# Flamingo block on 8 cores: PSUM scratch for small VectorE results, context loads alone on the SyncE queue, first two heads straight from SBUF, 48-row score matmuls, first chunk in halves

## The chip, the cores and the metric

One Trainium2 chip, all 8 cores. Every core runs the same program on its own 128 of the 1024 rows of x and on a full copy of the context. There is no exchange between cores. The time is the device time in microseconds of the slowest core; of the kernel before it is 329.58 us in the median of 3 runs (329.54 to 331.03). Engines are called PE (TensorE), DVE (VectorE), ACT (ScalarE), POOL (GpSimd) and SP (SyncE, which here only issues DMAs).

## The reference, cut to what matters

```python
x = x + tanh(g_xattn) * attention(layernorm(x), ctx)      # x: 4 x 256 x 256, ctx: 4 x 1601 x 256
x = x + tanh(g_ffn)   * moe(layernorm(x))                 # 64 experts, top 8, and a shared one

# attention, 16 heads of 16; all 4 * 1601 = 6404 context rows are keys for all 1024 queries
q = x @ Wq + bq;  k, v = split(ctx @ Wkv + bkv)
q, k = fq_sym(q / 4, axis=-1), fq_sym(k, axis=-1)   # scale max|.|/127 over the 16 of a head, round
v = fq_sym(v, axis=keys)                            # one scale for each of the 256 columns
a = softmax(q @ k.T);  a = round(a / (max a / 255)) * (max a / 255)
out = (a @ v) @ Wp + bp
```

Everything is float32. Since the scale of v needs all keys, v is rounded only when the last chunk has been projected.

## The kernel before, in words

Each core computes k and v for all 6404 keys itself. The kernel has three stages: the **projections** (to about 131 us), the **attention** over 16 heads (to about 258 us), and **output projection and experts**.

*Projections.* The context comes transposed (256 features over 2 x 128 partitions) in 13 chunks of 512 columns (`KC`), the last of 260. A chunk c goes this way. SP loads it into one of two buffers `ctxc` (`load`, 512 KB). ACT rounds it to the high half of a two-part float32 (`split_high`, L518, to `ctx_hi`); DVE and POOL subtract that for the low half, one of the two feature blocks each (`split_low`, L944 and L420, to `ctx_lo`). PE projects keys (`project_k`: for each of 4 tiles of 128 keys six products and a bias matmul, L684, into `pk`) and, one chunk later, values (`project_v`, into `pv`). DVE quantises the keys (`quantise`): `amax` (L982), `kscale` (L983), `kinv` (L984), `kint` (L987, which frees `pk` for the next chunk), `kq` (L994). POOL splits `kq` into three bf16 parts (`split_keys`). PE transposes the parts (`turn_keys`, to `pt`), ACT copies them to one of two buffers `turned` (`take_turned`, L533), and SP stores them to a DRAM scratch `kT_parts` (`store`, 768 KB a chunk, L329). ACT copies v (`take_v`, L523) and DVE takes its maxima (`v_maxima`, L1000). Here and there the query work is put in: layer norm of x (L963 to L968), its transpose (L718), the product with Wq (L728), quantisation in four steps at chunks 3 to 5 (L1010 to L1018).

The order on each engine is the order of the code; all waits are semaphores written by hand, and each engine runs strictly in that order. SP's one queue holds `load(c)` and then `store(c - 4)`, the three stores of the queries (L366), five loads for later, and the load of the queries (L377). A `load(c)` waits until the low halves of chunk c - 2 are made; a `store` waits for its `take_turned`.

*Attention.* For a head u, SP loads its 48 rows (16 features x 3 parts) of all keys from `kT_parts` to one of two buffers `kT` (`load_head`). PE multiplies seven pieces of keys (772, five of 1024, 512) into PSUM (`scores`, L776) and DVE copies each piece to SBUF with its maximum (L1044). ACT takes exp to uint8 over the whole head (L585), PE transposes that in packed words, ACT, POOL and PE bring it to `a @ v`. `kT` and `qT` have 128 rows, 48 of them used; POOL zeroes both ahead (L438, L452), since the matmul contracts over all 128 rows. The last three chunks of head 0 come straight from `turned` (L387); the other ten of head 0, and all of head 1, come from `kT_parts`: head 1's last three in an own load (L395), after all stores have landed (L394). Head 2 on wait for that too.

*Between them.* After the last chunk DVE makes the scale of v (`vcol`, `sv`, `vinv`, L1028 to L1030), ACT and POOL round v to int8, PE transposes it, four bytes at a time (`turn_values`, spread over the score pieces by `VTURNS`), ACT keeps it (`keep_values`) and POOL unpacks it to bf16 in `v` (L473), which lies in the same memory as `turned` and so waits until the stores have landed.

## Time and profile before

| | |
|---|---|
| median of 3 runs | 329.58 us (329.54 to 331.03) |
| profiled execution: time, span of its slowest core | 328.02 us, 325.9 us |
| busy: PE, PEld, DVE | 263.4, 204.8, 268.4 us (81, 63, 82% of the span) |
| busy: ACT, POOL | 212.1, 207.1 us (65, 64%) |
| spans of the cores | 316.4 to 325.9 us |
| mean granted TensorE clock of the cores | 0.946 to 0.968 |
| DMA | 41.63 MB, 128 GB/s in the mean |
| chain that ended last, by engine | DVE 43%, PE 31%, DMA 14%, ACT 6% |

The profile is one execution, of the slowest core; all times below are from the start of its span. The execution took 328.02 us, 2.1 us more than its span and 1.6 us less than the median of the runs. In rows of instructions the columns are start, duration, engine and line, operation, output and inputs with their shapes, count, and in brackets the idle time of the engine just before it with what ended it. A merged row of several instructions has their whole time. Ends of matmuls are modelled, so PE's rows overlap.

### The profile page before, as it was taken

How to read it: one execution, taken by the hardware profiler on the slowest of the kernel's cores; microseconds unless marked ns; L12 is line 12 of the kernel's file. 1: busy time of each engine (PE TensorE's matmuls, PEld its weight loads, DVE VectorE, ACT ScalarE, POOL GpSimd, SP SyncE). 2: the span in 40 equal slices, each digit the busy share in tenths (PEclk: the TensorE clock that was granted, in tenths of full speed). 3: DMA queues.
4: the chain of work that ended last, by engine and by line, in shares of the span. 5: the costliest groups of instructions: out<-in, count | busy, mean ns of one | idle time of the engine just before them, and what ended most of it. 6: DMA issues, size and time to landing. Idle time of an engine off the chain costs nothing.

```text
span 325.9 us, 6041 instructions; the slowest of 8 cores (316.4 to 325.9 us)
## 1 busy us (share of the span) xinstructions
PE 263.4 (81%) x2374; PEld 204.8 (63%) x2394; DVE 268.4 (82%) x457; ACT 212.1 (65%) x228; POOL 207.1 (64%) x149
## 2 busy tenths in 40 slices
PE   0659997899949999655788888888888768999996
PEld 0548786788848887332355555555555557878885
DVE  0787996999477998965999999999999996686641
ACT  2423434614153445992999999999999967676632
POOL 0428874775646666949788888778888881362321
PEclk9989999979978999995999999999999975999999
DMA  7740099963997249377488887745551019940000
GB/s 147 199 129 2 9 157 208 200 170 65 174 186 201 97 112 186 105 138 105 82 181 184 181 203 210 172 78 95 86 100 27 0 31 306 403 142 19 0 2 17
DMA packets 22044, 41.63 MB, mean 128 GB/s; under 512 B 3584, under 2 KB 16080, under 8 KB 21248
## 3 DMA queue, kind: packets, MB, share of 16 engines
q1 hardware_dynamic: 22016, 41.25, 56.7%
q8 instruction: 19, 0.31, 0.4%
q14 instruction: 9, 0.07, 0.1%
HBM read 30.95 MB, written 10.16 MB: 126 GB/s over the span
## 4 chain that ended last, share of the span: by engine, by line
DVE 43%; PE 31%; DMA 14%; ACT 6%; issue 3%; SPq 3%; POOL 0%; DVEq 0%; ACTq 0%; POOLq 0%
DVE s L1044 29%; DMA ctxc<-in_ctxT 9%; PE pacc L919 4%; PE pk L84 3%; PE pk L85 2%; PE pk L86 2%; DMA kT_parts<-turned 2%; DMA kT<-kT_parts 2%; PE pgu L86 2%; PE pgu L84 2%; PE pgu L85 2%; PE pv L86 2%; PE pv L84 2%; PE pv L85 2%; ACT e L585 2%
## 5 line engine op out<-in xcount | busy, mean ns | idle before, releaser
L1044 DVE TENSOR_SCALAR_CACHE_REDUCE s<-ps 128x1024 f32<-128x1024 f32 (+2 forms) x112 | 117.9, 1106 | 6.2 <-PE ps L776 6.2
L486 POOL TENSOR_SCALAR pT<-words 128x2048 bf16<-128x2048 uint8 (+1 forms) x56 | 86.8, 1575 | 20.5 <-ACT words L593 20.5
L585 ACT ACTIVATE e<-s,bias,sq 128x6404 uint8<-128x6404 f32 x15 | 85.9, 5725 | 8.2 <-DVE bias L1035 8.2
L776 PE MATMUL ps<-kT,qT 128*128 128x512 bf16 (+1 forms) x188 | 57.9, 382 | 26.4 <-DVE s L1044 11.9
L776 PEld LDWEIGHTS ps<-kT,qT 128*128 128x128 bf16 x208 | 13.4, 98 | 46.6 <-DVE s L1044 27.9
L523 ACT ACTIVATE vT<-pv,bv 128x512 f32<-128x512 f32 (+1 forms) x25 | 15.7, 675 | 41.4 <-PE pv L86 41.4
L430 POOL TENSOR_TENSOR kr<-kq 128x1024 f32<-128x1024 f32 (+1 forms) x13 | 24.3, 1869 | 27.7 <-DVE kq L994 27.6
L84 PE MATMUL pk<-wkv_hi,ctx_hi 128*128 128x256 f32 x94 | 32.8, 349 | 6.3 <-DVE kint L987 6.3
L814 PEld LDWEIGHTS po<-v,pT 128*128 128x128 bf16 (+1 forms) x832 | 27.5, 97 | 10.7 <-DVE pT L1066 2.7
L797 PE MATMUL pw<-ident,e 128*128 128x128 f32 x192 | 30.2, 282 | 3.0 <-ACT e L610 1.7
L797 PEld LDWEIGHTS pw<-ident,e 128*128 128x128 f32 x192 | 24.5, 145 | 12.8 <-ACT e L610 2.3
L420 POOL TENSOR_TENSOR ctx_lo<-ctxc,ctx_hi 128x512 fp32r<-128x512 f32 (+1 forms) x13 | 19.5, 1501 | 17.7 <-ACT ctx_hi L518 17.7
L814 PE MATMUL po<-v,pT 128*128 128x16 bf16 (+1 forms) x832 | 27.8, 171 | 3.0 <-DVE pT L1066 2.5
L518 ACT CAST ctx_hi<-ctxc 128x1024 fp32r<-128x1024 f32 (+1 forms) x13 | 13.1, 1011 | 24.0 <-DMA ctxc<-in_ctxT 24.0
L508 POOL TENSOR_TENSOR act_in<-gu,share 128x256 f32<-128x256 f32 (+1 forms) x17 | 12.0, 712 | 26.0 <-DVE gu L1138 25.9
L85 PE MATMUL pk<-wkv_lo,ctx_hi 128*128 128x256 f32 x94 | 28.5, 304 | 0.0
L86 PE MATMUL pk<-wkv_hi,ctx_lo 128*128 128x256 f32 x94 | 28.4, 302 | 0.0
L433 POOL TENSOR_TENSOR klo<-kr 128x1024 bf16<-128x1024 f32 (+1 forms) x13 | 26.5, 2041 | 1.0
L84 PEld LDWEIGHTS pk<-wkv_hi,ctx_hi 128*128 128x128 f32 x94 | 20.4, 217 | 7.4 <-issue 7.3
L944 DVE TENSOR_TENSOR ctx_lo<-ctxc,ctx_hi 128x512 fp32r<-128x512 f32 (+1 forms) x13 | 13.5, 1039 | 13.7 <-ACT ctx_hi L518 13.7
L1094 DVE TENSOR_TENSOR w_lo<-w,w_hi 128x1024 fp32r<-128x1024 f32 x14 | 17.2, 1233 | 7.8 <-ACT w_hi L633 7.8
L84 PE MATMUL pv<-ctx_hi,wkv_hi 128*128 128x512 f32 (+1 forms) x50 | 20.7, 414 | 0.1
(183 smaller groups left out, 631.3 us busy)
## 6 DMA issues: line engine op xcount, KB each, us to landing
w<-in_experts SPq DMA_DIRECT2D x16, 768.0 KB, 7.9
kT_parts<-turned SPq DMA_DIRECT2D x12, 768.0 KB, 7.6
kT<-kT_parts SPq DMA_DIRECT2D x14, 600.4 KB, 6.4
ctxc<-in_ctxT SPq DMA_DIRECT2D x12, 512.0 KB, 9.2
kT<-kT_parts SPq DMA_DIRECT2D x2, 480.0 KB, 7.0
wkv<-in_Wkv SPq DMA_DIRECT2D x2, 256.0 KB, 7.0
kT_parts<-turned SPq DMA_DIRECT2D x1, 390.0 KB, 7.4
ctxc<-in_ctxT SPq DMA_DIRECT2D x1, 260.0 KB, 4.0
```

The source lines that it names most:

```text
L84: nc.tensor.matmul(out, a_hi, b_hi, start=start, stop=False)
L85: nc.tensor.matmul(out, a_hi, b_lo, start=False, stop=False)
L86: return nc.tensor.matmul(out, a_lo, b_hi, start=False, stop=stop)
L420: pool.tensor_tensor(ctx_lo[:, c % CTXS, 1, 0:width(c)], ctxc[:, c % 2, 1, 0:width(c)], ctx_hi[:, c % CTXS, 1, 0:width(c)].bitcast(F32), A ...
L430: pool.tensor_tensor(flat(kr1[:, b])[:, 0:n], flat(kq[:, b])[:, 0:n], split_view(kq, b)[:, 0:n], ALU.subtract).then_inc(rest_ready, 1)
L433: pool.tensor_tensor(klo[b][:, :, :].rearrange("p i d -> p (i d)")[:, 0:n], flat(kr1[:, b])[:, 0:n], split_view(kr1, b)[:, 0:n], ALU.subtr ...
L486: nc.gpsimd.tensor_scalar(*unpacking(u % 2, g), 1.0, 0.0, ALU.mult, ALU.add).then_inc(unpacked, 1)
L585: nc.scalar.activation(e8[:, u % 2, :], s[:, u % 2, :], ACT.Exp, bias=bias[:, u % 2:u % 2 + 1], scale=sq[:, u:u + 1], accum_out=sums[:, u: ...
L776: mm = nc.tensor.matmul(ps[:, piece_buffer(u, c), b - a:b - a + m], qT[:, u, :], kT[:, u % 2, b:b + m], start=True, stop=True)
L797: mm = nc.tensor.transpose(out[0:m, (t % 4) * P:(t % 4 + 1) * P], ew[:, t * P:t * P + m], ident[:, :])
L814: mm = nc.tensor.matmul(po[:, u * HD:(u + 1) * HD], pT[0:m, u % 2, t, :], v[0:m, u, t, :], start=(t == 16 * order[0]), stop=(t == min(16 * ...
L1044: nc.vector.tensor_scalar(s[:, j, a:a + w], ps[:, piece_buffer(u, c), 0:w], 1.0, None, ALU.mult, ALU.max, accum_out=smax[:, j, c:c + 1]).t ...
```

## The change

- **Small results in PSUM.** `amax` of chunks 5, 6 and 8 to 11, `qmax`, `vcol` and the scaled queries are written to unused parts of the PSUM bank `pq` and read from there. `sq` is made from `qmax` and not from `qscale`.
- **Queues.** SP no longer stores to DRAM: ACT issues each `store(c)` right behind its `take_turned(c)`, and the three stores of the queries too. SP has the context loads, small loads, and `near`.
- **Heads 0 and 1.** For every chunk, `near(c)` copies the rows of heads 0 and 1 from `turned` to `kT` (2 DMAs of 48 x 512 bf16). Nothing of these heads is read from `kT_parts`.
- **48 rows.** `kT` and `qT` have 48 partitions, so score matmuls contract over 48 rows. The zeroing on POOL goes. The bias matmul of the keys contracts over 3 rows instead of 128, and DVE makes its three rows on 3 partitions.
- **Context.** Three buffers instead of two; `load(c)` waits for the low halves of chunk c - 3. The host lays each chunk out so that a partition's 2 x 512 values are 4 KB in one piece (before: two pieces of 2 KB, 25.6 KB apart from partition to partition). `Wkv` is laid out by halves in the same way.
- **First chunk.** It is loaded and split in two halves of 256 columns; the keys' first two tiles need only the first. Before that, PE runs 18 matmuls on ones (`warm`) in three groups, the first as soon as `ones` is made.
- **Moved work.** Statistics of x go from ahead of chunk 0's quantisation to behind it, the normalisation itself (`finish_h`) behind chunk 1's; the queries' later steps come one chunk later each. `turn_values` goes one a score piece, from piece 2 on. The scaling of `bp` and `Wp` on POOL goes from ahead of the unpacking of v to behind heads 8 and 9.

```diff
+            ("bk3", [PARTS, D], BF16), ...  ("qT", [QR, H, P], BF16), ...  ("kT", [QR, 2, NK], BF16)
+        qmax, amax_near, vcol = pq[:, 0:H], pq[:, 3 * H:7 * H], pq[:, KC - KD:KC]
-        VTURNS = [0] * 4 + [1] * 3 + [2] * 5
+        VTURNS = [0] * 2 + [1] * NC
...
             def load(c):
-                if c >= 2:
-                    sp.wait_ge(lo0_ready, c - 1)
-                    sp.wait_ge(lo1_ready, c - 1)
-                sp.dma_start(ctxc[:, c % 2, :, 0:width(c)],
-                             ctx_view[:, :, c * KC:c * KC + width(c)]).then_inc(ctx_in[c % 2], 16)
-
-            def store(c):
+                if c >= RAW:
+                    sp.wait_ge(lo0_ready, c - RAW + 1)
+                    sp.wait_ge(lo1_ready, c - RAW + 1)
+                w = width(c)
+                sp.dma_start(ctxc[c % RAW][:, :, 0:w],
+                             io["ctx"][c * D * KC:c * D * KC + D * w].rearrange("(p k n) -> p k n", p=P, k=KD)
+                             ).then_inc(ctx_in[c % RAW], 16)
+
+            def near(c):
                 sp.wait_ge(turned_taken, c + 1)
-                sp.dma_start(kT_d[:, :, :, c * KC:c * KC + width(c)].rearrange("g p t n -> p t g n"),
-                             turned[:, c % 2, :, :, 0:width(c)]).then_inc(stored[c % 2], 16)
+                w = width(c)
+                for u in range(NEAR):
+                    sp.dma_start(kT[:, u, c * KC:c * KC + w],
+                                 turned[u * HD:(u + 1) * HD, c % 2, :, 0, 0:w]).then_inc(near_in[c % 2], 16)
...
-            sp.dma_start(wkv[:, :, 0:D], wkv_view[:, :, 0:D]).then_inc(wk_in, 16)
-            load(0)
+            sp.dma_start(wkv[:, :, 0:D], io["Wkv"][0]).then_inc(wk_in, 16)
+            first = io["ctx"][0:D * KC].rearrange("(p k n) -> p k n", p=P, k=KD)
+            sp.dma_start(ctxc[0][:, :, 0:D], first[:, :, 0:D]).then_inc(first_in, 16)
+            sp.dma_start(bk, io["bkv"][:, 0:D].broadcast_to([PARTS, D])).then_inc(bk_in, 16)
+            sp.dma_start(ctxc[0][:, :, D:KC], first[:, :, D:KC]).then_inc(ctx_in[0], 16)
             sp.dma_start(ident[:, :], io["eye"]).then_inc(bk_in, 16)
...
+            for c in range(NC - 4, NC):
+                near(c)
+            for b in range(2):
+                sp.wait_ge(stored[b], 16 * len(range(b, NC, 2)))
+            for u in range(2, 5):
                 load_head(u)
...
         def _(act):
+            def store(c):
+                act.wait_ge(turned_taken, c + 1)
+                act.dma_start(kT_d[:, :, :, c * KC:c * KC + width(c)].rearrange("g p t n -> p t g n"),
+                              turned[:, c % 2, :, :, 0:width(c)]).then_inc(stored[c % 2], 16)
...
                 if 1 <= c < NC - 2:
                     take_turned(c if c > 1 else 0)
+                    store(c if c > 1 else 0)
...
         def _(pe):
+            pe.wait_ge(made, 1)
+            warm(12)
             pe.wait_ge(w_lo, 1)
+            warm(4)
+            pe.wait_ge(hi_first, 1)
+            warm(2)
             project_k(0)
-            pe.wait_ge(bk_in, 32)
-            pe.wait_ge(h_ready, 1)
-            for k in range(KD):
-                mm = nc.tensor.transpose(pq[:, k * P:(k + 1) * P], h[:, k * P:(k + 1) * P], ident[:, :])
...
         def _(dve):
+                peak = amax_near if 5 <= c < NC - 1 and c != 7 else amax
-                kst.then(nc.vector.tensor_reduce(amax[:, 0:n * H], ph, AX.X, ALU.max, apply_absolute_value=True))
-                kst.then(nc.vector.tensor_scalar(scale[:, 0:n * H], amax[:, 0:n * H], 1.0 / 127.0, QMIN, ALU.mult, ALU.max))
+                kst.then(nc.vector.tensor_reduce(peak[:, 0:n * H], ph, AX.X, ALU.max, apply_absolute_value=True))
+                kst.then(nc.vector.tensor_scalar(scale[:, 0:n * H], peak[:, 0:n * H], 1.0 / 127.0, QMIN, ALU.mult, ALU.max))
...
-                    q.then(nc.vector.tensor_scalar(sq[:, :], qscale[:, :], 0.25, None, ALU.mult))
+                    q.then(nc.vector.tensor_scalar(sq[:, :], qmax, 0.25 / 127.0, QMIN, ALU.mult, ALU.max))
-                    q.then(nc.vector.tensor_tensor(qh, qh, last_axis(qinv[:, :], HD), ALU.mult))
-                    nc.vector.tensor_scalar(qint[:, :], qf[:, :], ROUND, ROUND, ALU.add, ALU.subtract).then_inc(qint_ready, 1)
+                    q.then(nc.vector.tensor_tensor(qs.rearrange("p (h e) -> p h e", e=HD), qh, last_axis(qinv[:, :], HD),
+                                                   ALU.mult))
+                    nc.vector.tensor_scalar(qint[:, :], qs, ROUND, ROUND, ALU.add, ALU.subtract).then_inc(qint_ready, 1)
```

How SP's queue stands in the middle of the projections, before:

```order
L324 DMA ctxc<-in_ctxT 128x2x512 [waits lo1_ready,lo0_ready]
L329 DMA kT_parts<-turned 384x2x512 [waits turned_taken]
L366 DMA qT_rows<-qturn 128x2x128 [waits q_taken]
L366 DMA qT_rows<-qturn 128x2x128 x2
L373 DMA wp<-in_Wp 128x2x256
L373 DMA bp<-in_bp 128x256
L373 DMA gates<-in_g_xattn 128x1
L373 DMA gates<-in_g_ffn 128x1
L373 DMA router<-in_router 128x2x65
L324 DMA ctxc<-in_ctxT 128x2x512 [waits lo1_ready,lo0_ready]
```

and there now:

```order
L328 DMA ctxc<-in_ctx 128x1024 [waits lo1_ready,lo0_ready]
L336 DMA kT<-turned 48x1x512 [waits turned_taken]
L336 DMA kT<-turned 48x1x512
L378 DMA wp<-in_Wp 128x2x256
L378 DMA bp<-in_bp 128x256
L378 DMA gates<-in_g_xattn 128x1
L378 DMA gates<-in_g_ffn 128x1
L378 DMA router<-in_router 128x2x65
L328 DMA ctxc<-in_ctx 128x1024 [waits lo1_ready,lo0_ready]
```

The stores and the wait for the queries have left the row ahead of the load of chunk 9; two small copies to `kT` stand in their place.

How DVE stands at the start, before, from the first `wkv_lo` to the first `amax`:

```order
L944 TENSOR_TENSOR ctx_lo<-ctxc,ctx_hi 128x512
L939 TENSOR_TENSOR wkv_lo<-wkv,wkv_hi 128x2x256
L961 CAST identb<-ident 128x128
L963 BN_STATS stats<-x 128x6
L964 BN_AGGR mv<-stats 128x2
L965 TENSOR_SCALAR ln<-mv 128x1
L105 RECIPROCAL ln<-ln 128x1
L106 TENSOR_SCALAR ln<-ln 128x1
L107 TENSOR_SCALAR ln<-ln 128x1
L108 TENSOR_TENSOR ln<-ln 128x1
L968 TENSOR_SCALAR h<-x,mv,ln 128x256
L944 TENSOR_TENSOR ctx_lo<-ctxc,ctx_hi 128x512
```

and now:

```order
L984 TENSOR_TENSOR ctx_lo<-ctxc,ctx_hi 128x2x256
L968 TENSOR_TENSOR ctx_lo<-ctxc,ctx_hi 128x256
L968 TENSOR_TENSOR ctx_lo<-ctxc,ctx_hi 128x512
L962 TENSOR_TENSOR wkv_lo<-wkv,wkv_hi 128x2x256
L989 CAST identb<-ident 128x128
L1016 TENSOR_REDUCE amax<-pk_first 128x64
L1017 TENSOR_SCALAR kscale_first<-amax 128x64
L1018 RECIPROCAL kinv<-kscale_first 128x64
L1021 TENSOR_TENSOR kint<-pk_first,kinv 128x1024
L993 BN_STATS stats<-x 128x6
L994 BN_AGGR mv<-stats 128x2
L995 TENSOR_SCALAR ln<-mv 128x1
```

Chunk 0's quantisation has moved ahead of all work on x and of the split of chunk 2.

## Rows read from the trace of the kernel before

**Rows 1.** The page's second part, 40 slices: DMA engines in tenths, and their rate.
```profile
DMA  7740099963997249377488887745551019940000
GB/s 147 199 129 2 9 157 208 200 170 65 174 186 201 97 112 186 105 138 105 82 181 184 181 203 210 172 78 95 86 100 27 0 31 306 403 142 19 0 2 17
```
**Rows 2.** The chain of waits, in order of time: start, us, what.
```profile
39.97 10.28 DMA ctxc<-in_ctxT
...
80.28 9.75 DMA ctxc<-in_ctxT
...
136.34 7.38 DMA kT_parts<-turned
...
144.17 6.84 DMA kT<-kT_parts
```
**Rows 3.** Timeline of DVE: amax of chunks 0, 7, 10, 11, 12, and one split.
```profile
20.79 1.21 DVE L982 TENSOR_REDUCE amax<-pk_first 128x64 f32<-128x1024 f32 x1
...
79.36 1.23 DVE L982 TENSOR_REDUCE amax<-pk 128x64 f32<-128x1024 f32 x1
...
91.13 0.69 DVE L944 TENSOR_TENSOR ctx_lo<-ctxc,ctx_hi 128x512 fp32r<-128x512 f32 x1 [5.66 <-ACT ctx_hi L518]
...
109.19 1.23 DVE L982 TENSOR_REDUCE amax<-pk 128x64 f32<-128x1024 f32 x1
...
116.75 1.23 DVE L982 TENSOR_REDUCE amax<-pk 128x64 f32<-128x1024 f32 x1 [0.42 <-PE pk L684]
...
123.46 0.96 DVE L982 TENSOR_REDUCE amax<-pk 128x48 f32<-128x768 f32 x1 [0.96 <-PE pk L684]
```
**Rows 4.** Timeline of the start, all engines.
```profile
7.65 1.04 ACT L518 CAST ctx_hi<-ctxc 128x1024 fp32r<-128x1024 f32 x1 [2.98 <-DMA ctxc<-in_ctxT]
...
9.33 1.49 DVE L953 TENSOR_TENSOR bkr<-bk 128x256 f32<-128x256 f32 x1
...
10.68 0.55 PE L84 MATMUL pk_first<-wkv_hi,ctx_hi 128*128 128x256 f32 x1 [10.68 <-POOL ctx_lo L420]
...
13.26 1.04 ACT L518 CAST ctx_hi<-ctxc 128x1024 fp32r<-128x1024 f32 x1 [4.56 <-DMA ctxc<-in_ctxT]
...
16.20 0.28 PE L684 MATMUL pk_first<-bk,ones 128*128 128x256 bf16 x1
```
**Rows 5.** Timeline of DVE: small operations, one of them read from PSUM.
```profile
57.68 1.60 DVE L1015 TENSOR_SCALAR sq<-qscale 128x16 f32<-128x16 f32 x1
...
67.36 1.87 DVE L1018 TENSOR_SCALAR qint<-qf 128x256 bf16<-128x256 f32 x1
...
72.77 0.97 DVE L983 TENSOR_SCALAR kscale<-amax 128x64 f32<-128x64 f32 x1
...
118.00 0.20 DVE L983 TENSOR_SCALAR kscale<-amax 128x64 f32<-128x64 f32 x1
...
129.89 0.99 DVE L1029 TENSOR_SCALAR sv<-vcol 128x2 f32<-128x2 f32 x1
...
282.11 0.28 DVE L1119 TENSOR_SCALAR probs<-po,lmax 128x64 f32<-128x64 f32 x1
```
**Rows 6.** Window of 60 to 70 us: busy of each engine, PEclk, DMA share, GB/s.
```profile
60.00:70.00 10.00, 8.01 (x57) 6.98 (x57) 9.83 (x11) 3.57 (x5) 6.69 (x5) 0.83 1.04 217
```
**Rows 7.** SP's timeline of issues: start, how long the issue took.
```profile
83.63 3.17 SPq L324 DMA_DIRECT2D ctxc<-in_ctxT  x1
```
**Rows 8.** Timeline of DVE's score copies: first of heads 0, 2, 3, 4; piece 5 of head 1.
```profile
131.00 0.94 DVE L1044 TENSOR_SCALAR_CACHE_REDUCE s<-ps 128x772 f32<-128x772 f32 x1
...
146.88 1.23 DVE L1044 TENSOR_SCALAR_CACHE_REDUCE s<-ps 128x1024 f32<-128x1024 f32 x1 [2.83 <-PE ps L776]
...
152.01 0.96 DVE L1044 TENSOR_SCALAR_CACHE_REDUCE s<-ps 128x772 f32<-128x772 f32 x1 [3.09 <-PE ps L776]
...
159.91 0.96 DVE L1044 TENSOR_SCALAR_CACHE_REDUCE s<-ps 128x772 f32<-128x772 f32 x1
...
167.49 0.96 DVE L1044 TENSOR_SCALAR_CACHE_REDUCE s<-ps 128x772 f32<-128x772 f32 x1
```

More of the change, by code:

```diff
@@ L191, in program @@
                 stage |= place_psum(stack, specs)
-        x, ident, identb, ones, bk3, bv, sq, sv, vinv, vcol, vm = (
-            kept[n] for n in ("x", "ident", "identb", "ones", "bk3", "bv", "sq", "sv", "vinv", "vcol", "vm"))
+        x, ident, identb, ones, bk3, bv, sq, sv, vinv, vm = (
+            kept[n] for n in ("x", "ident", "identb", "ones", "bk3", "bv", "sq", "sv", "vinv", "vm"))
         stats, mv, ln, stats2, mv2, ln2, smax, nmax, bias, sums, rsum, last_sums = (
@@ L225, in program @@
             sem(n) for n in ("x_in", "wk_in", "wv_in", "bk_in", "bv_in", "q_in", "ffn_in"))
-        ctx_in = [sem("ctx_in0"), sem("ctx_in1")]
+        ctx_in = [sem(f"ctx_in{n}") for n in range(RAW)]
+        first_in, hi_first, lo_first = sem("first_in"), sem("hi_first"), sem("lo_first")
         made = sem("made")
@@ L244, in program @@
         heads_in = [sem("heads_in0"), sem("heads_in1")]
-        tails_in = [sem(f"tails_in{n}") for n in range(TAILS)]
+        near_in = [sem("near_in0"), sem("near_in1")]
         scored, copied, max_ready, bias_ready, exped = (
@@ L559, in _ @@
                                    pq[:, 0:P].bitcast(BF16)).then_inc(q_taken, 1)
+                    act.wait_ge(q_taken, 1)
+                    for part in range(PARTS):
+                        act.dma_start(qT_d[:, :, part, :].rearrange("g p n -> p g n"),
+                                      qturn[:, :, :]).then_inc(q_stored, 16)
                 if c == NC - 3:
@@ L570, in _ @@
                     take_turned(NC - 1)
+                    store(NC - 1)
                 out, values, inverse = rounding(k, piece)
@@ L682, in project_k @@
                         pe.wait_ge(bk3_ready, 1)
-                        pe.wait_ge(made, 1)
-                    mm = nc.tensor.matmul(out[:, i, :], ones[:, :], bk3[:, :], start=False, stop=True)
+                    mm = nc.tensor.matmul(out[:, i, :], ones[0:PARTS, :], bk3[:, :], start=False, stop=True)
                 mm.then_inc(k_ready, 1)
@@ L711, in turn_keys, with warm @@
                 mm.then_inc(turned_ready, 1)
+            def warm(n):
+                for _ in range(n):
+                    nc.tensor.matmul(pv[:, 1, :].rearrange("p (a n) -> p a n", n=P), ones[:, :],
+                                     ones[:, :].unsqueeze(1).broadcast_to([P, KC // P, P]), start=True, stop=True)
+            pe.wait_ge(made, 1)
+            warm(12)
             pe.wait_ge(w_lo, 1)
+            warm(4)
+            pe.wait_ge(hi_first, 1)
+            warm(2)
             project_k(0)
-            pe.wait_ge(bk_in, 32)
-            pe.wait_ge(h_ready, 1)
-            for k in range(KD):
-                mm = nc.tensor.transpose(pq[:, k * P:(k + 1) * P], h[:, k * P:(k + 1) * P], ident[:, :])
-            mm.then_inc(hT_turned, 1)
             for c in range(1, NC + 1):
@@ L723, in _ @@
                     project_k(c)
-                if c == 1:
+                if c == 2:
+                    pe.wait_ge(bk_in, 32)
+                    pe.wait_ge(h_ready, 1)
+                    for k in range(KD):
+                        mm = nc.tensor.transpose(pq[:, k * P:(k + 1) * P], h[:, k * P:(k + 1) * P], ident[:, :])
+                    mm.then_inc(hT_turned, 1)
+                if c == 3:
                     pe.wait_ge(hT_ready, 1)
```

224 lines of the change are left out of this document (113 added, 111 removed).

## The prediction, as written before the changed kernel had run

> **What bounds the kernel now.** I read the DMA line of the page first: the engines are full in most slices from 40 to 125 us, and nearly idle from 22 to 40 us [rows 1]. So transfers come in lumps, and some start late. The chain of waits says where this is on the path: two context loads of about 10 us each, at 40 and at 80 us, and at the end of the projections a store and a head load behind each other, 136 to 151 us [rows 2]. Then I read DVE's timeline at one mark per chunk, the start of `amax`. From chunk 0 to 7 there are 58.57 us, or 8.4 a chunk; from 7 to 11 37.39 us, or 9.3; but from 10 to 11 only 7.56, and there DVE waits 0.42 us for PE [rows 3]. In that step no load is late: 7.56 us is PE's own pace, and the floor for the others. At the start PE waits 10.68 us, needs from 10.68 to 16.48 us for chunk 0's keys, and then stands until DVE has made `h` [rows 4]. In the attention DVE's score copies follow each other without a gap and set 7.58 us a head (159.91 to 167.49), after two stops of 2.83 and 3.09 us [rows 8]. So: projections by loads, stalls and PE; attention by DVE. Nothing in the change alters the 7.58 us.
>
> **The start.** Before, chunk 0 is there at 7.65 us and chunk 1 at 13.26 [rows 4]. Now the keys need only half of chunk 0, but also the bias chain, which stands ahead of `lo_first` on DVE and waits for `ident`, now queued fifth. It began at 9.33 us before; I leave that and the queue's landing times as they are within a us. Then PE starts at about 10, not 10.68. The four tiles ran 5.80 us, the last at 0.84 a tile once the clock was up (estimate from the timeline of that stretch, 15.36 to 16.20); with PE busy beforehand all four take 3.4, so the keys end near 13.5 instead of 16.5. After that the first `amax` waits for DVE: the split of chunk 1, `wkv_lo` of the values and `identb`. What goes from ahead of it is x's statistics, root and `h`, and the split of chunk 2 (17 to 20.8 us before). If chunk 1 lands as before, at 13.26, `amax` starts at about 16.5; if the 4 KB pieces bring it 3 us earlier, at 14. I take 15.0: **-5.8** (bounds -3 and -7.5).
>
> **Chunks 0 to 7.** Small operations: `kscale` took 0.97 us with POOL at work and 0.20 without, on the same 64 values [rows 5]. What stretches it is POOL's use of SBUF at the same time, so reading it from PSUM should take the stall away. The nearest row that reads PSUM has 0.28 us for 64 values [rows 5]. Bounds: nothing saved if the write to SBUF is what waits, or 0.7 each. I take 0.7, nearest to that row: chunks 5 and 6 give 1.4. `sq` 1.60 to 0.2 gives 1.4; `qint` 1.87 to about 0.4 gives 1.5. Together -4.3, and all of it is on the path, for DVE hardly stands still there: 9.83 of 10 us busy from 60 to 70 [rows 6]. The normalisation of x comes back here, behind chunk 1: +2.2 (`h` took 1.4 beside POOL, the steps 0.8). The load at 39.97 that ended at 50.25 [rows 2] made DVE wait 3 us before chunk 4; with three buffers and no store ahead of it, it is issued two chunks before it is needed, and then PE is what is late; PE was busy through 40 to 50 us, so I count 2.5 of it. Sum: -4.3 + 2.2 - 2.5 = **-4.6** (bounds -1 and -7). A step of 7.7 us a chunk results, just over PE's floor.
>
> **Chunks 7 to 11.** The load of chunk 9 stood behind the query stores and five small loads and cost DVE 5.66 us [rows 3]; it now has only two small copies ahead. The next step, 9.72 us, still had its effects, among them a drop of the granted clock. Four steps at the floor are 30.24 instead of 37.39: **-7.2** (bounds -4 and -7.2; the floor excludes more). Stores are issued by ACT. SP needs about 0.6 us for one; ACT is busy 3.8 us of each step (value copies 1.26, rounding 1.04, turned 1.45), so 4.4 of 7.6 and it does not show.
>
> **The end of the projections.** Step 11 to 12 stays. `sv` took 0.99 us on 2 values [rows 5] and would take 0.2: **-0.8**.
>
> **The attention.** Heads 0 and 1 come from `near`; the last piece's rows are copied right after the last `take_turned`, so the 2.83 us go [rows 8]. Head 2 needs all stores. The last one was issued at 136.34, 5.3 us after the first score copy [rows 8], behind six copies and another store, and took 7.38, then the load 6.84 [rows 2]. Now ACT issues it at +2.9; alone in the queue I give it 4.5 to 7.4 us, and the load 6.84: head 2 is there at +14.2 to +17.1, and heads 0 and 1 are done at 2 x 7.4 = +14.8. Thus 3.09 becomes 0 to 2.3; I take 0.3. What is late next is ACT: `turn_values` now ends at piece 14, so `exp(1)` starts at about +17 and ends at +22.9, where DVE wants to start head 3 at +22.4: +0.5. Together -2.83 - 2.8 + 0.5 = **-5.1** (bounds -3 and -5.9). The zeroing on POOL (7 x 1 us) and the scaling were beside other work: 0.
>
> The 48-row matmul has no row here. Bounds: PE's share of a head is hidden under DVE in either case, 0; if 48 rows ran at half pace, 13 matmuls of 0.22 us would add 2.8 us to PE's real load a head, still within 7.58: 0 too. The Trainium skill, TensorE: Matmul & The Clock Gate, Step-by-step, says of a weight load that it scales with columns and "row count K doesn't matter here"; no trace here shows it, and it would leave the sum as it is.
>
> **The sum.** -5.8 - 4.6 - 7.2 - 0.8 - 5.1 = -23.5. From the profiled execution's 328.02 that is 304.5. The median of the runs stood 1.56 above that execution; with this added the forecast is **306 us**, a gain of 7%.
>
> **The rivals.**
> *A. Loads stay slow and the start does not move.* For it: the first loads share all 16 engines with 2 MB of other small loads, and the DMA line is at 7 in the first two slices [rows 1]. Then chunk 1 is no earlier or even later, `ident` is late in its new place, and the start gives -1 rather than -5.8; three buffers still hide the later loads. 306 + 4.8 = 311.
> *B. Transfers become the floor.* A full chunk moves 512 + 768 + 96 KB = 1.41 MB. From 60 to 70 us the engines were full at 217 GB/s [rows 6]: 6.5 us, below 7.56. At the rates of some full slices in 40 to 90 us, 157 to 174 GB/s [rows 1], it is 8.1 to 9.0 us. With 8.4 that is +0.8 a chunk on eleven chunks, +9, so 315. The longer pieces of the loads speak against it. The Trainium skill, DMA: Bandwidth & Descriptors, Issuing engines are not separate DMA queues, speaks for it: a second issuing engine brings no engines and no bandwidth, only issue time. By that rule the move to ACT gains only what stood in SP's row (the chain's 80.28 load), which is what I count.
> *C. PSUM does not free the small operations.* If their write to SBUF waits as well, `kscale`, `sq` and `qint` stay as they are: +4.3 and part of the step above the floor after chunk 7, +1.5; 312.
> *D. Slower: ACT is held by its stores.* An issue takes long when the queue is full: one load's took 3.17 us [rows 7]. ACT runs in order, so value copies, `split_high` and `take_turned` stand behind it, and PE and DVE wait for these. ACT has 7.56 - 3.8 = 3.8 us free a chunk. The change is then slower from an issue of 3.8 + 23.5 / 12 = 5.8 us a store; held for as long as a store takes to land, 7.38, it costs 12 x 3.6 = 43: 349. SP's stores took 0.6 us against it, with the same queue length.
> *E. More than forecast.* Chunk 1 at 10 us, the clock never drops, head 2 without a stop: 300.
>
> **How the numbers follow.** Forecast 0.60 (own range 302 to 310), A 0.12, B 0.11, C 0.08, E 0.06, D 0.03 (of which a little ends equal). The range 299 to 316 holds the forecast, A, C, E and most of B, about 0.9 with their spread taken off to 0.8. A measurement of this kernel tells about 0.5% (1.6 us) from no change. Every case but D is faster by more: faster 0.96, same 0.01, slower 0.03.
>
> **What would show it.** First `amax` at about 15 us and the first warm tiles of keys at 0.84 us; `amax` steps of 7.6 to 8 us from chunk 4 to 11; `kscale` at 0.2 to 0.3 in chunks 5, 6 and 8 to 11, but still up to 0.97 in chunk 7; no wait of ACT for a context load after chunk 2; first score copy at about 112.6 (131.0 less 18.4); head 1's pieces without a gap; head 2 at +15; 7.58 a head as before; from the last score copy to the end as before. I am wrong if the steps stay above 8.3 with DMA full (B), if ACT shows idle time ended by nothing, ahead of a value copy (D), or if the granted clock is lower through the attention.

## The result: slower by 16%, and the profile after

The changed kernel takes **381.1 us** in the median (380.6 to 382.2, 4 runs) against 330.3 us for the kernel before in the same session: a ratio of 1.157, 95% interval 1.153 to 1.161. Forecast were 306 us, range 299 to 316. The profiled execution is 380.62 us, its span 378.5 us. The mean granted clock of the cores is 0.722 to 0.750, where it was 0.946 to 0.968. Here and below the medians are over all runs of a kernel, while the ratios leave out those few in which one die ran at a lower clock and the time was some per cent longer.

The page of the changed kernel: span, busy times, the slices, the chain, and five groups of instructions (busy us, mean ns | idle before and what ended it).

```profile
span 378.5 us, 6104 instructions; the slowest of 8 cores (369.4 to 378.5 us)
PE 357.1 (94%) x2412; PEld 221.3 (58%) x2412; DVE 268.7 (71%) x458; ACT 214.3 (57%) x229; POOL 198.2 (52%) x142
...
PE   6798899999999949999999999999999997899997
...
PEclk9659999999999985555555555555555558699999
DMA  6800299867953373344456654423333001983000
...
PE 83%; DVE 9%; DMA 3%; issue 2%; ACT 2%; SPq 1%; POOL 0%; ACTq 0%; DVEq 0%; POOLq 0%
...
L1085 DVE TENSOR_SCALAR_CACHE_REDUCE s<-ps 128x1024 f32<-128x1024 f32 (+2 forms) x112 | 122.8, 1109 | 51.1 <-PE ps L802 51.1
...
L802 PE MATMUL ps<-kT,qT 48*128 48x512 bf16 (+1 forms) x208 | 100.7, 592 | 3.6 <-DMA kT<-turned 2.9
...
L823 PE MATMUL pw<-ident,e 128*128 128x128 f32 x192 | 51.9, 425 | 0.9 <-ACT words L602 0.6
...
L840 PE MATMUL po<-v,pT 128*128 128x16 bf16 (+1 forms) x832 | 29.9, 175 | 3.5 <-DVE pT L1107 3.2
```

The PEclk line tells most of it: 18 slices at 5, from about 142 to 312 us, where the attention is. PE is busy 357 us instead of 263, DVE as long as before (268.7 against 268.4), and the score copies wait 51.1 us for the score matmuls. PE holds 83% of the chain; before it was DVE 43%, PE 31%.

The same by stretches, in windows of the changed kernel (busy us and count of PE, PEld, DVE, ACT, POOL, then PEclk, DMA share, GB/s):

```profile
12.00:14.00 2.00, 2.00 (x10) 1.55 (x9) 1.17 (x2) 1.33 (x2) 1.12 (x1) 0.50 1.14 226
...
30.00:130.00 100.00, 97.62 (x719) 78.20 (x718) 81.71 (x103) 41.19 (x49) 57.35 (x33) 1.00 0.65 146
130.00:160.00 30.00, 24.70 (x109) 9.21 (x108) 20.69 (x44) 21.58 (x19) 21.00 (x18) 0.64 0.46 87
160.00:250.00 90.00, 89.31 (x580) 39.41 (x579) 64.61 (x131) 61.46 (x49) 49.49 (x33) 0.50 0.51 117
250.00:310.00 60.00, 60.00 (x436) 27.05 (x435) 42.96 (x85) 39.63 (x32) 33.55 (x25) 0.50 0.22 42
```

And the window of the kernel before that answers to the row of 160 to 250 us:

```profile
160.00:250.00 90.00, 74.86 (x918) 48.92 (x932) 89.62 (x190) 87.70 (x69) 73.67 (x47) 1.00 0.68 142
```

A PE that is busy without a gap is held at 0.50, the 1.2 GHz level, for some 170 us, and 580 matmuls are recorded in 90 us where there were 918. DVE, full before, has 25 us free. DVE's first score copy of a head in the changed kernel:

```profile
132.52 0.94 DVE L1085 TENSOR_SCALAR_CACHE_REDUCE s<-ps 128x772 f32<-128x772 f32 x1
145.74 0.96 DVE L1085 TENSOR_SCALAR_CACHE_REDUCE s<-ps 128x772 f32<-128x772 f32 x1 [0.48 <-PE ps L802]
156.26 0.96 DVE L1085 TENSOR_SCALAR_CACHE_REDUCE s<-ps 128x772 f32<-128x772 f32 x1 [0.57 <-PE ps L802]
...
178.34 0.96 DVE L1085 TENSOR_SCALAR_CACHE_REDUCE s<-ps 128x772 f32<-128x772 f32 x1 [0.69 <-PE ps L802]
189.46 0.96 DVE L1085 TENSOR_SCALAR_CACHE_REDUCE s<-ps 128x772 f32<-128x772 f32 x1 [0.70 <-PE ps L802]
...
300.62 0.96 DVE L1085 TENSOR_SCALAR_CACHE_REDUCE s<-ps 128x772 f32<-128x772 f32 x1 [0.70 <-PE ps L802]
```

A head takes 11.12 us (178.34 to 189.46) instead of 7.58 [rows 8]. From head 2 to head 15 that is 144.4 us against 98.8 (152.01 to 250.85 in the timeline of before): **+45.5 us** of the 52.6 by which the span grew. The start to the first `amax` gave 1.8 (20.79 to 18.97), chunks 0 to 7 cost 5.9 (64.43 against 58.57), chunks 7 to 11 gave 2.7, from there to the first score copy 0.2 was lost, from there to head 2 2.7, and behind head 15 2.8.

### The profile page after: what moved, and what is told of

Its sections match the earlier page's. It is cut to its first block, busy times and chain, and to the rows that moved or that the text cites. A ratio compares the mean times of both kernels' runs of the same rounds, so it can differ in the third digit from the quotient of the medians.

```text
span 378.5 us, 6104 instructions; the slowest of 8 cores (369.4 to 378.5 us)
## 1 busy us (share of the span) xinstructions
PE 357.1 (94%) x2412; PEld 221.3 (58%) x2412; DVE 268.7 (71%) x458; ACT 214.3 (57%) x229; POOL 198.2 (52%) x142
## 3 DMA queue, kind: packets, MB, share of 16 engines
q10 hardware_dynamic: 11008, 10.03, 12.2%
## 4 chain that ended last, share of the span: by engine, by line
PE 83%; DVE 9%; DMA 3%; issue 2%; ACT 2%; SPq 1%; POOL 0%; ACTq 0%; DVEq 0%; POOLq 0%
PE ps L802 24%; PE pw L823 13%; PE po L840 5%; PE pk L84 5%; PE pt L723 4%; PE pacc L942 4%; PE pv L84 3%; PE pk L85 3%; PE pk L86 3%; PE pv L86 3%; PE pk L698 3%; PE pv L85 3%; PE pgu L84 2%; PE pgu L86 2%; PE pgu L85 2%
## 5 line engine op out<-in xcount | busy, mean ns | idle before, releaser
L1085 DVE TENSOR_SCALAR_CACHE_REDUCE s<-ps 128x1024 f32<-128x1024 f32 (+2 forms) x112 | 122.8, 1109 | 51.1 <-PE ps L802 51.1
L802 PE MATMUL ps<-kT,qT 48*128 48x512 bf16 (+1 forms) x208 | 100.7, 592 | 3.6 <-DMA kT<-turned 2.9
L823 PEld LDWEIGHTS pw<-ident,e 128*128 128x128 f32 x192 | 34.1, 214 | 36.6 <-issue 35.1
L823 PE MATMUL pw<-ident,e 128*128 128x128 f32 x192 | 51.9, 425 | 0.9 <-ACT words L602 0.6
L517 ACT ACTIVATE vT<-pv,bv 128x512 f32<-128x512 f32 (+1 forms) x25 | 15.7, 675 | 56.7 <-PE pv L86 56.7
L840 PE MATMUL po<-v,pT 128*128 128x16 bf16 (+1 forms) x832 | 29.9, 175 | 3.5 <-DVE pT L1107 3.2
L802 PEld LDWEIGHTS ps<-kT,qT 48*128 48x128 bf16 x208 | 16.1, 110 | 29.1 <-issue 18.3
L602 ACT COPY words<-ps 65x128 uint32<-65x128 uint32 x14 | 3.7, 261 | 41.3 <-PE ps L823 41.3
L410 POOL TENSOR_TENSOR ctx_lo<-ctxc,ctx_hi 128x512 fp32r<-128x512 f32 (+2 forms) x13 | 16.5, 1270 | 15.4 <-ACT ctx_hi L512 15.4
L84 PEld LDWEIGHTS pk<-wkv_hi,ctx_hi 128*128 128x128 f32 x94 | 18.6, 198 | 7.2 <-issue 3.3
L526 ACT COPY turned<-pt 128x1536 uint32<-128x1536 uint32 (+1 forms) x13 | 18.1, 1396 | 7.6 <-PE pt L723 6.0
```

Source lines behind the costliest of these rows:

```text
L84: nc.tensor.matmul(out, a_hi, b_hi, start=start, stop=False)
L526: nc.scalar.copy(turned[:, c % 2].bitcast(U32)[:, :, :, 0:w], pt[:, :, :, :].bitcast(U32)[:, :, :, 0:w]).then_inc(turned_taken, 1)
L802: mm = nc.tensor.matmul(ps[:, piece_buffer(u, c), b - a:b - a + m], qT[:, u, :], kT[:, u % 2, b:b + m], start=True, stop=True)
L823: mm = nc.tensor.transpose(out[0:m, (t % 4) * P:(t % 4 + 1) * P], ew[:, t * P:t * P + m], ident[:, :])
L840: mm = nc.tensor.matmul(po[:, u * HD:(u + 1) * HD], pT[0:m, u % 2, t, :], v[0:m, u, t, :], start=(t == 16 * order[0]), stop=(t == min(16 * ...
L1085: nc.vector.tensor_scalar(s[:, j, a:a + w], ps[:, piece_buffer(u, c), 0:w], 1.0, None, ALU.mult, ALU.max, accum_out=smax[:, j, c:c + 1]).t ...
```

## The experiments

At the start there were two theories. **T1:** PE is slow because of the few rows: score matmuls over 48 rows (and the bias matmul over 3) keep the granted clock low. **T2:** the clock fell for another reason, a stop of PE at the end of the projections (the chain has a wait of 5.02 us for `kT<-turned` there, from 137.16) or the new order at the start, and the rows have no part in it. Ratios are against the kernel before in the same session, with their 95% intervals.

### Rows put back, one use at a time

`e1_scores128`: the changed kernel, `kT` and `qT` with 128 rows again, 80 of them zeroed; scores over 128 rows.

```diff
-             ([], [("kT", [QR, 2, NK], BF16)], split_specs(0, 3)),
+             ([], [("kT", [P, 2, NK], BF16)], split_specs(0, 3)),     # qT the same; POOL zeroes both
```

> The changed kernel, only kT and qT have 128 partitions again, zeroed by POOL in the first 8 us, and the score matmuls contract over 128 rows. R: granted clock 1.0 in the attention, 7.6 us a head, about 381 - 50 = 331 us, with the projections as slow as in the changed kernel (8.64 us a chunk). G: the wait for the copy is still there, so the clock stays at 0.5 and the time at 381.

Measured: 327.9 us, ratio 0.988 (0.984 to 0.993). In 160 to 250 us the clock is 1.00 and PE does 935 matmuls. From 10 to 30 us it still stands at 0.57 in this core.

`e2_bias128`: the changed kernel, only the keys' bias matmul over 128 rows.

```diff
-                    mm = nc.tensor.matmul(out[:, i, :], ones[0:PARTS, :], bk3[:, :], start=False, stop=True)
+                    mm = nc.tensor.matmul(out[:, i, :], ones[:, :], bk3[:, :], start=False, stop=True)
```

> The changed kernel, only the bias matmul of the keys contracts over 128 rows (three rows and zeros) instead of 3. R: a chunk costs 7.6 us and not 8.64 (four changes of row count less, 0.27 us each), 11 us in all, and the clock of 12 to 28 us, which stood at 0.5, rises within 4 us, another 6 us; the attention stays at 0.5: about 364 us. G: rows are of no account, the step stays 8.64: 381.

Measured: 371.7 us, ratio 1.119 (1.114 to 1.125). The clock is 0.50 in the attention. From 10 to 30 us it is 0.83 on all eight cores, where the changed kernel has 0.50 to 1.00, five of its eight cores 0.66 or less. The late chunks are 7.5 us apart (93.21, 100.74, 108.30) instead of 8.64.

`e3_both128`: both.

> The changed kernel with both: 128 rows in the score matmuls and in the bias matmul. All else of the change stays. R: what is left is what the prediction counted: 7.6 us a chunk, clock 1.0 in the attention, about 308 us (306 to 314). G: 381 or, with the faster projections, 370.

Measured: 322.9 us, ratio 0.972 (0.966 to 0.977). With all rows back the change does make the kernel faster, by 9 us and not by 23.5. So T1 holds for the sum of the two, and T2 falls as far as the changed order goes. What was left of the forecast was looked for from e8 on.

### The few rows alone, in the kernel before

`e4_before_rows48`, `e6_before_rows64`, `e5_before_rows96`: the kernel before, with nothing changed but the rows over which the score matmuls contract. Its other rows hold zeros, so the results are the same.

```diff
-  mm = nc.tensor.matmul(ps[...], qT[:, u, :], kT[:, u % 2, b:b + m], start=True, stop=True)
+  mm = nc.tensor.matmul(ps[...], qT[0:48, u, :], kT[0:48, u % 2, b:b + m], start=True, stop=True)   # 64, 96
```

> The kernel before, only the score matmuls contract over rows 0 to 47 of kT and qT instead of 128. Theory R (rows): score matmuls over 48 rows between matmuls over 128 rows keep the granted clock of the attention at 0.5, and a head then takes 11.1 us as in the changed kernel instead of 7.58; 14 heads more by 3.5 us: about 378 us. Theory G (gap): the clock fell in the changed kernel because PE waited near 140 us for the copy of the last chunk, and the rows are of no account: then the clock of the attention stays 1.0, 7.58 us a head, 330 us.

> The same over rows 0 to 63. A: between 48 and 96 rows, perhaps a clock that changes between its two levels, 340 to 379 us. B: 379 us, as with 48 and 96.

> The kernel before with score matmuls over rows 0 to 95 instead of 128 (the 48 rows in use and 48 zeros). Two readings of what 48 rows did. Rows (A): a matmul counts for the clock by the share of its rows, so 96 rows leave the attention at 1.0 most of the time: near 330 us, at most 345. Changes (B): each change between a matmul over all rows and one over fewer stops PE for a while (0.1 us and more, as the bias matmuls showed) and that idle time holds the clock down, whatever the number of rows: clock 0.5, about 379 us as with 48.

| rows of the score matmuls | us | ratio | PEclk in the attention |
|---|---|---|---|
| 128 (before) | 329.3 to 331.9 | 1 | 1.00 |
| 96 | 333.2 | 1.013 (1.005 to 1.020) | 0.94 (160 to 250 us) |
| 64 | 376.2 | 1.145 (1.138 to 1.152) | 0.50 |
| 48 | 379.0 | 1.141 (1.135 to 1.147) | 0.50 |

The window of e4, then of e5:

```profile
160.00:250.00 90.00, 89.30 (x580) 39.45 (x578) 64.66 (x130) 62.23 (x49) 50.86 (x35) 0.50 0.53 117
```

```profile
160.00:250.00 90.00, 79.20 (x872) 49.97 (x871) 87.96 (x186) 85.70 (x71) 69.26 (x46) 0.94 0.64 140
```

One edit of slices makes a loss of 47 us: e4 has the same 580 matmuls in 90 us as the changed kernel. And since 80 of the 128 rows that are left out held zeros, it is not a matter of the data in them. That ends T2 as it stands: the rows have the main part in it.

### A change of rows, without few rows

Perhaps the chip minds not the rows but the change of row count from one matmul to the next. `e11_before_short48`: the kernel before, whose 128-row score matmuls stay; ahead of each stands one over 48 rows and 16 columns.

```diff
+  nc.tensor.matmul(ps[..., b - a:b - a + 16], qT[0:48, u, :], kT[0:48, u % 2, b:b + 16], start=True, stop=True)
   mm = nc.tensor.matmul(ps[...], qT[:, u, :], kT[:, u % 2, b:b + m], start=True, stop=True)
```

> The kernel before with its 128-row score matmuls, and ahead of each an additional one over 48 rows and only 16 columns, overwritten by it. That has all the changes of row count of the 48-row kernel and hardly any work over few rows (208 x 16 columns). A: clock 1.0 in the attention, about 331 us, up to 335 if PE's time for the changes shows. B: clock 0.5 and 375 us or more, as in the kernel with 48-row scores.

Measured: 340.9 us, ratio 1.038 (1.030 to 1.047), with the clock at 1.00 from 160 to 250 us. The change of count does not bring the clock down. It has a price of its own, though. PE's timeline of e11:

```profile
171.50 0.18 PE L776 MATMUL ps<-kT,qT 48*128 48x16 bf16 x1
171.62 0.39 PE L778 MATMUL ps<-kT,qT 128*128 128x512 bf16 x1
171.94 0.18 PE L776 MATMUL ps<-kT,qT 48*128 48x16 bf16 x1
```

From one pair to the next are 0.44 us (171.50 to 171.94), where in this trace the engine's next work starts 0.23 us after a 128-row matmul of 512 columns alone (170.74 to 170.97), and a head takes 8.38 us instead of 7.58. How much of it is the count and how much the extra matmul with its weights, this run does not tell.

`e7_before_bias3`: the kernel before with the 3-row bias matmul of the change.

> The kernel before with its bias matmul over the first 3 rows of ones and bk3 instead of 128. Each of 51 bias matmuls costs PE 0.27 us more at clock 1.0, as between the changed kernel (1.11 us a tile) and the one with a 128-row bias (0.84): a chunk's floor goes from 7.56 to 8.64. Steps that waited for loads or DVE hide a part, the last four do not; and in the start, where the clock is at 0.5 from 21.6 to 25 us, it should stay down longer. About +8 us: 338 (334 to 345). If the bias matmul is of no account, 330.

Measured: 337.4 us, ratio 1.025 (1.018 to 1.031), as T1 expected: 338. Its granted clock is 1.00 from 30 to 120 us, and the changed kernel's too, so in the middle of the projections the 3-row matmuls cost time and not clock. PE's timeline of the changed kernel shows it within a tile of keys:

```profile
80.53 0.27 PE L85 MATMUL pk<-wkv_lo,ctx_hi 128*128 128x256 f32 x1
80.64 0.28 PE L86 MATMUL pk<-wkv_hi,ctx_lo 128*128 128x256 f32 x1
80.85 0.28 PE L698 MATMUL pk<-bk,ones 3*128 3x256 bf16 x1
81.06 0.39 PE L84 MATMUL pk<-wkv_hi,ctx_hi 128*128 128x256 f32 x1
81.29 0.28 PE L85 MATMUL pk<-wkv_lo,ctx_hi 128*128 128x256 f32 x1
```

Products follow each other after 0.11 to 0.12 us, but the 3-row matmul comes 0.21 behind the product ahead of it, the next product 0.21 behind it, and its own successor 0.23. A tile takes 1.11 us (80.85 to 81.97) instead of 0.84: 0.27 x 4 tiles = 1.08 a chunk, which is 8.64 less 7.56. PE sets the pace there, so all of it is on the path.

### How the clock falls, and whether it comes back

The changed kernel has a stop of PE just ahead of the attention, and so has the kernel before, from which e4 and e6 are made [rows 8]. That left open whether the rows bring the clock down or only keep it down. Two kernels, made from e8 (below): `e13_late48` has 48 rows in heads 8 to 15 only, `e14_early48` in heads 0 to 7 only.

```diff
-  qT[:, u, :], kT[:, u % 2, b:b + m]
+  qT[0:(QR if u >= 8 else P), u, :], kT[0:(QR if u >= 8 else P), u % 2, b:b + m]       # e14: u < 8
```

> The kernel with 128-row scores and bias and near one chunk later (314.8 us), but the score matmuls of heads 8 to 15 contract over 48 rows; heads 0 to 7 over 128. Theory 1, the few rows alone bring the clock down: within a few us of head 8's first score matmuls the granted clock falls from 1.00 to 0.50 with PE busy all along, and the last eight heads take about 11.1 us instead of 7.6. Time 315 + 8 x 3.5 = 343 us. Theory 2, the clock fell in the changed kernel because PE stood still for 5 us at the end of the projections, and few rows only keep it from rising again: here PE never stands long inside the attention, the clock stays at 1.00 and the time is 315 to 318 us.

> The same kernel the other way round: the score matmuls of heads 0 to 7 over 48 rows, of heads 8 to 15 over 128. If the rows of the score matmuls set the clock and nothing else does, the clock is 0.50 in the first eight heads (11.1 us each), and comes back to 1.00 in heads 8 to 15 (7.6 us each): 343 us again. If a clock that has fallen stays down while PE is busy throughout, whatever the rows, all heads take 11.1 us and the time is about 315 + 16 x 3.5 = 371 us.

Measured: e13 348.4 us, ratio 1.045 (1.035 to 1.055); e14 345.3 us, 1.033 (1.022 to 1.045). By the difference of these ratios to e8's 0.957, times 329.5 us, eight slow heads cost 29 and 25 us, each to about 4 us; 8 x 3.54 = 28.3 was to be expected. The windows of e13 around the change to 48 rows, whose first such matmul starts at 191.50:

```profile
190.00:191.00 1.00, 0.85 (x23) 0.66 (x19) 1.00 (x3) 1.00 (x1) 0.42 (x1) 1.00 0.53 215
191.00:192.00 1.00, 0.64 (x9) 0.18 (x5) 0.97 (x4) 1.00 (x4) 0.20 (x1) 1.00 0.00 0
192.00:193.00 1.00, 0.97 (x3) 0.17 (x4) 1.00 (x2) 1.00 (x3) 1.00 (x2) 0.56 0.19 38
193.00:194.00 1.00, 1.00 (x6) 0.67 (x6) 1.00 (x4) 0.84 (x2) 1.00 (x1) 0.50 0.84 205
```

And of e14, where the 128-row matmuls return at 214.15:

```profile
214.00:216.00 2.00, 2.00 (x18) 1.19 (x15) 1.37 (x6) 1.69 (x4) 1.61 (x2) 0.50 0.38 90
216.00:218.00 2.00, 2.00 (x14) 1.48 (x13) 2.00 (x6) 1.78 (x1) 2.00 (x2) 0.84 0.98 189
```

The clock falls right where the 48-row matmuls begin, though PE's wait ahead of the first is only 0.35 us, and comes back where they end (1.00 from 217 to 218). Heads are 7.58 us apart up to 192.12 and 11.1 from 203.40 on in e13, and the other way round in e14 (11.0 to 11.1 up to 215.09, then 7.58). So the stop at the end of the projections is not needed for it; the rows alone do it.

### Where the rest of the forecast went

`e8_near_later`: e3, with `near(c)` one place later in SP's row.

```diff
-                if c >= 4:
-                    near(c - 4)
+                if c >= 5:
+                    near(c - 5)
```

> The changed kernel with 128 rows in both kinds of matmul, and SP's near(c) one place later: load(c), near(c - 5) instead of near(c - 4). There a context load stood behind near, which waits for the turned keys, so it was issued 5 us late and landed in up to 15 us with PE waiting. If that order is what keeps the gain of the 128-row version at 9 us and not 23, the steps of chunks 4 to 11 come to 7.6 us on every core and the time to about 312 (308 to 316). If the transfers themselves are the floor, nothing changes: 322.

Measured: **314.8 us, ratio 0.957 (0.953 to 0.960)**, spans 309.5 to 311.9. It beats both kernels. In e3, SP stood at `near` until `turned` was taken, with the next context load behind it. The chain of waits of e3:

```profile
50.58 14.60 DMA ctxc<-in_ctx
...
72.92 14.91 DMA ctxc<-in_ctx
```

Two loads land 14.6 and 14.9 us after their issue in this slowest core, and chunk 8's `amax`, ahead of which DVE splits chunk 9, comes at 89.53 there instead of 79.80 in the same core of e8. e3's other cores had their first score copy at 116.4 to 122.5 us, this one at 128.35.

`e9_no_psum`: e8 with the small results in SBUF again. `e10_no_warm`: e8 without the 18 warm matmuls. `e12_old_layout`: e8 with the context in pieces of 2 KB.

```diff
-        qmax, amax_near, vcol = pq[:, 0:H], pq[:, 3 * H:7 * H], pq[:, KC - KD:KC]       # e9
+        qmax, vcol = qmax_t[:, :], vcol_t[:, :]
-            warm(12)                                                                   # e10
-                             io["ctx"][c * D * KC:c * D * KC + D * w].rearrange("(p k n) -> p k n", p=P, k=KD)   # e12
+                             io["ctxT"].rearrange("(k p) n -> p k n", p=P)[:, :, c * KC:c * KC + w]
```

> The one before this (128 rows, near later) with all small results back in SBUF: amax, qmax, vcol, the scaled queries. The stalls come back, 0.7 us in kscale of six chunks, 1.4 in sq, 1.5 in qint, 0.8 in sv. If DVE sets the step, +4 to +6 us against the kernel with near later; if PE's 7.56 us are the floor, only chunks 4 to 6 and sv show: +2 to +3.

> 128 rows and near later, without the 18 matmuls on ones at the start. PE waits 4 us between them and the keys of chunk 0, and in the changed kernel the clock fell to 0.5 right after they began. If they are of no use, the first amax stays at 16.5 to 19 us and the time the same; if they save half of the slow stretch, +1.5 to +2 us without them.

> 128 rows and near later, with the context read from the old layout (2 KB pieces 25.6 KB apart). If the piece length sets the rate of the loads, they land in 9 to 15 us instead of 8, chunk 1 comes 2 to 3 us later at the start, +3 to +8 us; if not, the same time within 1 us.

Measured: e9 316.3 us (ratio 0.961, 0.958 to 0.964), e10 316.1 (0.962, 0.958 to 0.965), e12 315.1 (0.957, 0.954 to 0.959). None can be told from e8 with certainty. In e9 the steps 5 to 7 are 9.05 and 9.08 us instead of 7.56 and the first score copy comes 3.2 to 5.5 us later, core by core, yet the kernel loses only 1.5: what PSUM saves in the projections is mostly given back at the start of the attention. There DVE stands still in e8. Its timeline, two pieces of head 0:

```profile
121.64 1.22 DVE L1093 TENSOR_SCALAR_CACHE_REDUCE s<-ps 128x1024 f32<-128x1024 f32 x1
127.90 1.23 DVE L1093 TENSOR_SCALAR_CACHE_REDUCE s<-ps 128x1024 f32<-128x1024 f32 x1 [5.03 <-PE ps L809]
```

and the chain of waits of e8 names what PE waits for:

```profile
120.11 8.54 DMA kT<-turned
128.69 0.61 PE ps L809
```

The last `near` is two copies of 24.4 KB. They are issued at once, and the one in the chain lands after 8.54 us. Is such a copy slow, or are the stores of 768 and 390 KB beside it? `e15_stores_after_near`: e8, with the last two stores behind the landing of the copies.

```diff
+            sp.wait_ge(near_in[0], 16 * NEAR * len(range(0, NC, 2)))      # near_in[1] too; then SP issues
+            for c in range(NC - 2, NC): ...                               # store(11) and store(12)
-            store(NC - 2)                                                 # ACT; store(NC - 1) too
```

> The kernel with 128-row scores and bias and near one chunk later (314.8 us), but the stores of chunks 11 and 12 are issued by SP after all near copies have landed. There the copy of chunk 12's rows (49 KB) took 8.54 us in the chain, with the stores of 768 and 390 KB in flight beside it, and DVE waited 5.0 us in head 0. Theory 1, the stores beside it stretch the copy: it now lands in 2 to 3 us, and DVE's wait in head 0 falls from 5.0 to about 0. The stores start some 6 us later, so head 2 (store 7.4, load 6.8) is not there when heads 0 and 1 are done, and waits about 5 us: the time stays at 313 to 317 us. Theory 2, a copy of 48 rows in pieces of 1 KB is slow by itself: it still takes 6 to 8.5 us, both waits add up, and the time is 319 to 322 us.

Measured: 323.9 us, ratio 0.975 (0.970 to 0.980). The chain of waits:

```profile
127.90 2.73 DMA kT<-turned
...
131.35 9.94 DMA kT_parts<-turned
141.31 6.55 DMA kT<-kT_parts
```

The copy lands after 2.73 us (1.96 to 3.37 over the eight cores, against 6.55 to 8.54 in e8), so it was the stores. But then store and head load follow each other, 9.94 + 6.55 us, and DVE waits 8.72 us ahead of head 2. The copy and the stores want the DMA engines at the same moment, and either order leaves a hole. The time is 7 us above the upper end of what was expected. The wait ahead of head 2 is 3.7 us longer than the 5 us forecast; the rest came earlier: the first score copies are at 116.6 to 124.0 us on the eight cores, against 114.7 to 116.2 in e8, mostly by a step of 12.2 us between chunks 8 and 9, where loads took 10.4 us in the middle instead of 8.7. The code of that part is e8's. Why its transfers were slower in this run is open, and with it how much of e15's loss its edit made.

## Why the prediction was wrong, point by point

**The 48-row matmul: the step that failed.** The prediction gave it 0 with both bounds at 0 ("if 48 rows ran at half pace, 13 matmuls of 0.22 us would add 2.8 us to PE's real load a head, still within 7.58"). It took a slow row count to be the slowness of these 13 matmuls alone. What changed is the clock of the whole engine. A head also has PE transposes of the packed words: they went from 282 to 425 ns each, 30.2 to 51.9 us in all, and the score matmuls from 382 to 592 ns. The `a @ v` products hardly changed, 171 to 175 ns. The rows of before:

```profile
L797 PE MATMUL pw<-ident,e 128*128 128x128 f32 x192 | 30.2, 282 | 3.0 <-ACT e L610 1.7
...
L814 PE MATMUL po<-v,pT 128*128 128x16 bf16 (+1 forms) x832 | 27.8, 171 | 3.0 <-DVE pT L1066 2.5
```

PE's share of a head went to 11.12 us, and PE took over from DVE; the sentence "nothing in the change alters the 7.58 us" falls with it. The page's own busy share could have warned: in the window of the attention PE was busy 74.86 of 90 us at full clock, so there was room for 1.2 times as much, not for half the clock. The prediction did name a lower granted clock in the attention as what would refute it, but gave no rival and no chance to it.

The Trainium skill, TensorE: Matmul & The Clock Gate, Step-by-step, was cited there: for the load of weights "row count K doesn't matter here". For the load itself e14's trace agrees: at a granted clock of 0.50 the first two loads of a head take 0.13 us over 48 rows (at 203.11) and over 128 (at 214.12). It is a sentence on the load's time, and the 45.5 us were lost by the clock. Another sentence of the same page, under Why this matters for your kernels, says that a TensorE kept busy gets the full clock. Here the trace does not agree: PE was busy 60.00 of 60.00 us from 250 to 310 at a granted clock of 0.50.

**The 3-row bias matmul: not costed at all.** It is one line of the change and had no term. It costs 1.08 us a chunk, e7's 8 us alone. In five of the eight cores it also went with a lower clock at the start (e2, above), though not from 30 to 120 us. The "3.4 us for four warm tiles" of the start became 7.4 (11.55 to 18.97).

**The rest of the sum**, once the rows are 128 again: e8's slowest core against the kernel before.

| part | forecast | e8 |
|---|---|---|
| to the first `amax` | -5.8 | -5.1 (20.79 to 15.74) |
| chunks 0 to 7 | -4.6 | -3.4 (58.57 to 55.13) |
| chunks 7 to 11 | -7.2 | -6.3 (37.39 to 31.13) |
| chunk 11 to the first score copy | -0.8 | -0.8 (14.25 to 13.48) |
| first score copy to head 2 | -5.1 | **+1.9** (21.01 to 22.92) |
| head 2 to the end | 0 | -0.4 (173.89 to 173.5) |
| sum | -23.5 | -14.0 |

*The start:* near the forecast, but not by its reason, so partly by luck. The forecast let the keys end near 13.5 us and `amax` wait for DVE until 15.0. In e8 the four tiles run from 10.64 to 15.7, most of it at half the clock in spite of the work on ones (0.61 from 10 to 12 us, 0.53 from 12 to 14), and DVE waits for PE:

```profile
15.74 1.22 DVE L1024 TENSOR_REDUCE amax<-pk_first 128x64 f32<-128x1024 f32 x1 [1.70 <-PE pk_first L705]
```

e10, without that work, has its first `amax` at 15.6 to 19.1 us (mean of the cores 17.1), e8 at 15.7 to 17.4 (mean 16.5): about half a us. *Chunks 0 to 7:* the times forecast for results in PSUM came true (`kscale` 0.22 to 0.23 us, `sq` 0.17, `qint` 0.42, `sv` 0.16, where 0.28, 0.2, 0.4, 0.2 were forecast [rows 5]). DVE in the changed kernel:

```profile
67.38 0.23 DVE L1017 TENSOR_SCALAR kscale<-pq 128x64 f32<-128x64 f32 x1
71.12 0.17 DVE L1055 TENSOR_SCALAR sq<-pq 128x16 f32<-128x16 f32 x1
79.73 0.42 DVE L1059 TENSOR_SCALAR qint<-pq 128x256 bf16<-128x256 f32 x1
84.66 0.39 DVE L1017 TENSOR_SCALAR kscale<-amax 128x64 f32<-128x64 f32 x1
```

But for `kscale` PSUM was not the reason. In e9 it is in SBUF again, and takes 0.27 us in chunk 5 and 0.20 in chunks 6 and 7, while `sq` and `qint` are back at 1.59 and 1.87:

```profile
61.74 1.59 DVE L1064 TENSOR_SCALAR sq<-qmax_t 128x16 f32<-128x16 f32 x1
...
67.00 0.20 DVE L1026 TENSOR_SCALAR kscale<-amax 128x64 f32<-128x64 f32 x1
```

In the kernel before POOL zeroed a part of `kT` at just that moment, and `kscale` ended with it (72.77 to 73.74 [rows 5]); POOL's timeline:

```profile
72.70 0.98 POOL L452 MEMSET kT<- 128x1068 uint32 x1
```

In the changed kernel this zeroing is gone, in e8 and e9 it is over before the first chunk. So of the 4.3 us counted for PSUM only `sq` and `qint` hold, 2.9 (e9's two steps are longer than e8's by 1.49 and 1.52), and the 1.4 of `kscale` belong to the zeroing, to which the forecast gave 0. *Chunks 7 to 11:* 7.56 us a chunk is what e8 reaches (94.44 to 102.00). But the forecast took the loads to be ready two chunks ahead "with no store ahead of it", and left out that `near(c - 4)` waits in SP's row where the store had waited. Only e8's edit made the term true. *The attention's start:* the term counted the 2.83 us of head 1 as gone because the rows are copied right behind `take_turned`, and gave the copy no time of its own. It took 8.54 us beside the stores, and DVE waited 7.3 us in all for score matmuls in heads 0 and 1. Head 2 did come without a stop, as forecast.

**The rivals.** A, B, C and E did not occur as the cause; none was about PE's clock. B's mechanism, transfers that hold each other up, showed at two places, in e3's loads and in e8's last copy, without making the whole a matter of bandwidth. D ended on the right side, with the wrong mechanism: ACT's long waits in the changed kernel are for PE's value products (57.1 us), not behind its stores.
